# A graph layer's second x product in f32r parts, with the node stage's turns reordered

## What was changed

The x product of block 1 takes x in two f32r parts: `xh`, a rounded copy by ScalarE, and `xl = x - xh`, by GpSimd. The weights are split once into `wxh` and `wxl`. Three f32r products (high by high, high by low, low by high) stand for one f32 product. Block 0 keeps f32.

GpSimd's turn starts with the powers; then come the low part, which waits for tg of the same turn, and x+beta directly behind it, and then the gathers and the copy of the row numbers. The second power is done for two pairs at once. On VectorE the aggregates move one turn later, between rhn and npre; shift moves from lag -5 to -7; the one-hot test moves behind x_new. ScalarE does last_norm and squares at the end of its turn, and the squares go to `xn` and no longer to `yy`.

```diff
+        wxh, wxl = sb("wxh", [P, KC, G3], f32r), sb("wxl", [P, KC, G3], f32r)
+        xh, xl = sb("xh", [P, QU, D], f32r), sb("xl", [P, QU, D], f32r)
...
-            node_turns(sp, ((store_y, -7), (load_counts, 3), (load_x, 3), (load_rows, 2)), first=-3, last=7)
+            node_turns(sp, ((store_y, -8), (load_counts, 3), (load_x, 3), (load_rows, 2)), first=-4, last=8)
...
+                def x_lo(q, u):
+
+                    if not isinstance(q, int) or q >= 5:
+                        pool.wait_ge(S["n_tg"], q - 3)
+                    pool.wait_ge(S["n_xh"], q + 1)
+                    need(pool, S["n_mm"], q - QU + 1)
+                    nc.gpsimd.tensor_tensor(out=xl[:, u, :], in0=xts[:, u, D:2 * D], in1=xh[:, u, :].bitcast(f32),
+                                            op=ALU.subtract).then_inc(S["n_xl"], 1)
+
                 def add_beta(q, u):
-
-                    pool.wait_ge(S["n_a1"], min(q + 2, PAIRS) if isinstance(q, int) else q + 2)
...
                 def inv_std2(q, u):
-                    pool.wait_ge(S["n_v2"], q + 1)
-                    need(pool, S["n_y"], q - QU + 1)
-                    nc.gpsimd.tensor_tensor(out=rs2[:, u, :], in0=ve2[:, u, :], in1=halves[:, 0:2], op=ALU.pow)\
-                        .then_inc(S["n_r2"], 1)
-
-                node_turns(pool, ((gather_rows, 4), (inv_std1, -2), (inv_std2, -5), (add_beta, -2)), first=-4, last=5)
+                    if u % 2 == 1:
+                        pool.wait_ge(S["n_v2"], q + 1)
+                        need(pool, S["n_y"], q - QU + 1)
+                        nc.gpsimd.tensor_tensor(
+                            out=rs2[:, u - 1:u + 1, :].rearrange("p q h -> p (q h)"),
+                            in0=ve2[:, u - 1:u + 1, :].rearrange("p q h -> p (q h)"),
+                            in1=halves[:, :], op=ALU.pow).then_inc(S["n_r2"], 1)
+
+                node_turns(pool, ((inv_std1, -2), (inv_std2, -5), (x_lo, 1), (add_beta, -2), (gather_rows, 4), (copy_rows, 5)), first=-5, last=5)
...
+            nc.scalar.activation(wxh[:, :, :], whh[:, :, :], ACT.Copy).then_inc(wx_hi, 1)
+            act.wait_ge(wx_lo, 1)
...
+            def x_hi(q, u):
+                act.wait_ge(got_xt[u], 16 * (nth(q, u) + 1))
+                need(act, S["n_mm"], q - QU + 1)
+                nc.scalar.activation(xh[:, u, :], xts[:, u, D:2 * D], ACT.Copy).then_inc(S["n_xh"], 1)
...
-            node_turns(act, ((last_norm, -6), (tanh, -1), (gates0, 0), (mean_scale, 1), (squares, -4), (gates1, 0)), first=-1, last=7)
+            node_turns(act, ((tanh, -1), (gates0, 0), (mean_scale, 1), (x_hi, 2), (gates1, 0), (last_norm, -7), (squares, -4)), first=-2, last=7)
...
+            dve.wait_ge(wx_hi, 1)
+            nc.vector.tensor_tensor(wxl[:, :, :], whh[:, :, :], wxh[:, :, :].bitcast(f32), ALU.subtract).then_inc(wx_lo, 1)
...
-            node_turns(dve, ((gated_h, -1), (n_input, -1), (var_eps2, -5), (residual, -4), (one_hot, 2), (minus_mean, -4),
-                             (subtract_n, -1), (z_diff, -1), (x_new, -1), (scale_gamma, -3), (stats1, -1), (shift, -5),
-                             (aggregate1, -1), (var_eps1, -1)), first=-2, last=5)
+            node_turns(dve, ((gated_h, -1), (aggregate1, -2), (n_input, -1), (shift, -7), (var_eps2, -5), (var_eps1, -2), (residual, -4), (minus_mean, -4),
+                             (subtract_n, -1), (z_diff, -1), (x_new, -1), (one_hot, 2), (scale_gamma, -3), (stats1, -1)),
+                       first=-2, last=7)
...
-                for c in range(KC):
-                    last = mm(o[:, h, 0, :], xts[:, u, (2 * h + c) * P:(2 * h + c + 1) * P], whh[:, c, 0:2 * D],
-                              False, c == KC - 1, True)
-                last.then_inc(S[f"n_g{h}"], 1)
+
+                def with_x(to, n0, n1):
+                    for c in range(KC):
+                        if h == 0:
+                            last = mm(to, xts[:, u, c * P:(c + 1) * P], whh[:, c, n0:n1], False, c == KC - 1, True)
+                        else:
+                            hi, lo = (t[:, u, c * P:(c + 1) * P] for t in (xh, xl))
+                            mm(to, hi, wxh[:, c, n0:n1], False, False, True)
+                            mm(to, hi, wxl[:, c, n0:n1], False, False, True)
+                            last = mm(to, lo, wxh[:, c, n0:n1], False, c == KC - 1, True)
+                    return last
+
+                with_x(o[:, h, 0, :], 0, 2 * D).then_inc(S[f"n_g{h}"], 1)
                 mm(o[:, h, 1, D:2 * D], ones[:, :], bias_hn[:, :], False, False, True)
```

More of the change, by code:

```diff
@@ L165, in gnn_layer @@
         idx_ready, w1_hi, w1_ready = sem("idx_ready"), sem("w1_hi"), sem("w1_ready")
+        wx_hi, wx_lo = sem("wx_hi"), sem("wx_lo")
         b2_ready, wc_mm, wc_hi, wc_lo = sem("b2_ready"), sem("wc_mm"), sem("wc_hi"), sem("wc_lo")
@@ L190, in gnn_layer @@
         names = ("n_oh n_sg0 n_sg1 n_sc0 n_sc1 n_g0 n_g1 n_mm n_rz0 n_rz1 n_rhn n_npre n_tanh n_diff n_xb n_zd n_xn"
-                 " n_s1 n_a1 n_v1 n_r1 n_tg n_u n_nm2 n_sq2 n_v2 n_r2 n_nmr n_y").split()
+                 " n_xh n_xl n_s1 n_a1 n_v1 n_r1 n_tg n_u n_nm2 n_sq2 n_v2 n_r2 n_nmr n_y").split()
         S = {n: sem(n) for n in names}
@@ L353, in load_x @@
             def load_x(q, u):
+                need(sp, S["n_xl"], q - QU + 1)
                 need(sp, S["n_mm"], q - QU + 1)
@@ L416, in copy_rows @@
                 def copy_rows(q, u):
[L417 to L420, removed]
+                    if u % 2 == 0 and not summed:
+                        need(pool, S["n_oh"], q - QU + 2)
+                        nc.gpsimd.tensor_copy(rows_now[:, 2 * u:2 * u + 4], slot_row[:, bass.ds(2 * q, 4)])\
+                            .then_inc(idx_now, 1)
                 def gather_rows(q, u):
                     if u % 2 == 0 and not summed:
-                        copy_rows(q, u)
+                        pool.wait_ge(idx_now, 2 * E_TURNS + duo(q, u))
                     for h in range(2):
@@ L589, in squares @@
                 need(act, S["n_v2"], q - QU + 1)
-                need(act, n_stored[u], 16 * nth(q, u))
                 for h in range(2):
-                    last = nc.scalar.activation(yy[:, u, h * D:(h + 1) * D], uu[:, u, h * D:(h + 1) * D], ACT.Square,
+                    last = nc.scalar.activation(xn[:, u, h * D:(h + 1) * D], uu[:, u, h * D:(h + 1) * D], ACT.Square,
                                                 bias=nm2[:, u, h:h + 1], accum_out=sq2[:, u, h:h + 1])
@@ L916, in x_new @@
                 dve.wait_ge(S["n_zd"], q + 1)
+                need(dve, S["n_sq2"], q - QU + 1)
                 nc.vector.tensor_tensor(xn[:, u, :], zd[:, u % 2, :], nt[:, u % 2, :], ALU.add).then_inc(S["n_xn"], 1)
@@ L945, in var_eps2 @@
                 dve.wait_ge(S["n_sq2"], q + 1)
-                need(dve, S["n_r2"], q - QU + 1)
                 nc.vector.tensor_scalar(ve2[:, u, :], sq2[:, u, :], 1.0 / D, EPS_LN, ALU.mult, ALU.add)\
@@ L950, in shift @@
             def shift(q, u):
-                dve.wait_ge(S["n_r2"], q + 1)
+                dve.wait_ge(S["n_r2"], duo(q, u))
                 need(dve, S["n_y"], q - QU + 1)
@@ L1125, in node_products @@
             def node_products(q, u, h):
-                pe.wait_ge(got_xt[u], 16 * (nth(q, u) + 1))
+                if h == 0:
+                    pe.wait_ge(got_xt[u], 16 * (nth(q, u) + 1))
+                else:
+                    pe.wait_ge(S["n_xl"], q + 1)
                 pe.wait_ge(S[f"n_sc{h}"], q + 1)
                 o = pn[u % 2]
-                for c in range(KC):
-                    last = mm(o[:, h, 0, :], xts[:, u, (2 * h + c) * P:(2 * h + c + 1) * P], whh[:, c, 0:2 * D],
-                              False, c == KC - 1, True)
-                last.then_inc(S[f"n_g{h}"], 1)
+                def with_x(to, n0, n1):
+                    for c in range(KC):
+                        if h == 0:
+                            last = mm(to, xts[:, u, c * P:(c + 1) * P], whh[:, c, n0:n1], False, c == KC - 1, True)
+                        else:
+                            hi, lo = (t[:, u, c * P:(c + 1) * P] for t in (xh, xl))
[4 more added lines that the diff above has]
+                with_x(o[:, h, 0, :], 0, 2 * D).then_inc(S[f"n_g{h}"], 1)
                 mm(o[:, h, 1, D:2 * D], ones[:, :], bias_hn[:, :], False, False, True)
[L1134 to L1137, removed]
+                return with_x(o[:, h, 1, D:2 * D], 2 * D, G3)
             def products0(q, u):
```

## What the kernel has to compute

```python
h = jnp.concatenate([x[row], x[col]], axis=-1)
msgs = jax.nn.silu(h @ W1.T + b1) @ W2.T + b2
agg = jax.ops.segment_sum(msgs, row, num_segments=n_nodes)
agg = agg / (cnt + 1e-08)
gi = agg @ w_ih.T + b_ih
gh = x @ w_hh.T + b_hh
i_r, i_z, i_n = jnp.split(gi, 3, axis=-1)
h_r, h_z, h_n = jnp.split(gh, 3, axis=-1)
r = jax.nn.sigmoid(i_r + h_r)
z = jax.nn.sigmoid(i_z + h_z)
n = jnp.tanh(i_n + r * h_n)
x_new = (1.0 - z) * n + z * x
# layer norm of x_new with gamma and beta, then layernorm(x + that)
```

## Baseline

| what | value |
|---|---|
| median of three runs | 2348.32 us |
| the profiled execution | 2347.51 us, its span 2345.8 us |
| PE (TensorE matmul) busy | 2251.9 us, 96% |
| DVE (VectorE) busy | 2050.6 us, 87% |
| ACT (ScalarE) busy | 1500.1 us, 64% |
| POOL (GpSimd) busy | 1445.6 us, 62% |
| PE busy in the node stage, 1400 to 1800 us | 393.90 of 400 us |
| DVE busy there | 378.61 of 400 us |
| ACT and POOL busy there | 304.23 and 299.88 of 400 us |

### Its profile

How to read it: one execution, slowest core, us unless ns; L and a number is a source line. 1 busy time by engine, 2 the same in 40 slices (tenths; PEclk the granted TensorE clock), 3 DMA queues, 4 the chain that set the end, 5 groups by cost and what they waited for, 6 DMA issues and landing times.

```text
span 2345.8 us, 47200 instructions
## 1 busy us (share of the span) xinstructions
PE 2251.9 (96%) x10032; PEld 1602.9 (68%) x10032; DVE 2050.6 (87%) x6521; ACT 1500.1 (64%) x2961; POOL 1445.6 (62%) x1479
## 2 busy tenths in 40 slices
PE   5999999999999996999999999999999999999995
PEld 3888888888888885666666666666666666666663
DVE  5888888888888885799999999999999999999998
ACT  2545545445455453577777777777777777777776
POOL 4444444444444432577777777777777777777774
PEclk9999999999999998999999999999999999999998
DMA  4766766676667665566667666666666766666663
GB/s 137 243 243 245 249 244 243 245 249 244 243 245 249 243 235 211 198 228 227 224 222 228 228 231 219 225 218 225 218 222 224 224 219 223 226 222 225 219 220 112
DMA packets 200157, 527.51 MB, mean 225 GB/s; under 512 B 52392, under 2 KB 61248, under 8 KB 200128
## 3 DMA queue, kind: packets, MB, share of 16 engines
q1 hardware_dynamic: 124024, 320.32, 39.0%
q0 software_dynamic: 75264, 206.47, 27.2%
q10 hardware_dynamic: 840, 0.40, 0.1%
HBM read 475.16 MB, written 206.78 MB: 291 GB/s over the span
## 4 chain that ended last, share of the span: by engine, by line
PE 38%; DVE 25%; POOL 16%; issue 16%; DVEq 2%; DMA 1%; POOLq 1%; ACT 0%; SPq 0%; ACTq 0%
PE banks L980 35%; POOL rs L446 6%; POOL mg L373 5%; PE banks L996 4%; DVE zd L911 3%; DVE xn L917 3%; DVE st L958 3%; POOL rs L454 3%; DVE rhn L894 3%; DVE diff L906 3%; DVE tg L922 2%; POOL xb L439 2%; DVE oh L885 2%; DVE ag L964 2%; DVE uu L933 2%
## 5 line engine op out<-in xcount | busy, mean ns | idle before, releaser
L980 PE MATMUL banks<-whh,xts 128*128 128x512 f32 (+1 forms) x3136 | 1089.6, 486 | 0.0
L980 PEld LDWEIGHTS banks<-whh,xts 128*128 128x128 f32 x3136 | 552.2, 190 | 312.6 <-issue 281.9
L373 POOL DMA_INDIRECT mg<-messages,rows_now x392 | 468.2, 1194 | 171.5 <-issue 80.2
L373 POOL DMA_INDIRECT xsrc<-in_x,src_now x196 | 186.8, 953 | 390.9 <-PE banks L996 385.4
L439 POOL TENSOR_TENSOR xb<-xs,betab 128x512 f32<-128x512 f32 x196 | 250.5, 1278 | 198.3 <-DVE ag L964 198.3
L980 PE MATMUL banks<-mg,oh 128*128 128x512 f32 (+1 forms) x1568 | 323.3, 348 | 36.4 <-DVE npre L900 17.9
L508 ACT ACTIVATE msg<-banks 128x512 fp32r<-128x512 f32 (+1 forms) x392 | 192.3, 491 | 248.5 <-PE banks L980 220.0
L571 ACT ACTIVATE banks<-banks,rcount 128x768 f32<-128x768 f32 x392 | 326.4, 871 | 33.0 <-PE banks L980 23.3
L980 PEld LDWEIGHTS banks<-mg,oh 128*128 128x128 f32 x1568 | 253.8, 189 | 127.0 <-issue 75.1
L583 ACT ACTIVATE yy<-uu,nmr,rs 128x256 f32<-128x256 f32 x392 | 214.0, 593 | 168.9 <-DVE nmr L953 168.8
L685 DVE TENSOR_TENSOR msg<-banks,msg 128x512 fp32r<-128x512 f32 (+1 forms) x392 | 199.9, 551 | 100.3 <-ACT msg L508 100.3
(11 more groups left out here) (134 smaller groups left out, 4142.4 us busy)
## 6 DMA issues: line engine op xcount, KB each, us to landing
messages<-msg SPq DMA_DIRECT2D x196, 772.0 KB, 3.3
xts<-in_xt SPq DMA_DIRECT2D x196, 256.0 KB, 6.6
xs<-in_x SPq DMA_DIRECT2D x196, 256.0 KB, 3.5
out_y<-yy SPq DMA_DIRECT2D x196, 256.0 KB, 3.6
near<-tile_blocks SPq DMA_DIRECT2D x49, 128.0 KB, 4.4
mg<-messages,rows_now POOLq DMA_INDIRECT x392, 7.7
xsrc<-in_x,src_now POOLq DMA_INDIRECT x196, 3.9
xdst<-in_x,dst_now POOLq DMA_INDIRECT x196, 3.0
```

What stands on the lines that cost most here:

```text
L373: nc.gpsimd.indirect_dma_start(out=dst_tile, out_offset=None, in_=rows, in_offset=bass.IndirectOffsetOnAxis(ap=table, axis=0), bounds_chec ...
L980: return nc.tensor.matmul(out_, lhsT, rhs, start=start, stop=stop, skip_group_check=skip)
```

## On the chip

Faster: a run takes 1.7% less time than it did.

| | before | changed kernel |
|---|---|---|
| median | 2347.65 us (4 runs, 2345.4 to 2348.96) | 2308.45 us (4 runs, 2299.15 to 2311.27) |
| ratio | | 0.9828, 95% interval 0.9805 to 0.9851 |
| profiled execution | 2347.51 us, span 2345.8 | 2299.15 us, span 2297.3 |

The change makes the kernel 1.7% faster, 39 us by the medians. The predicted time was 2287 us with a range of 2262 to 2326 us. The profiled execution was the fastest of the four; the other three took 2306.20, 2310.71 and 2311.27 us, and no profile of those exists.

A forecast was written before the change was run, and what follows sets the result against it. The prediction took TensorE and VectorE, both nearly full, with GpSimd's wait every second turn, to bound the node stage; 0.33 us less in 196 turns, 65 us, minus some 4 us for setup and tail, gave 2287 us, range 2262 to 2326.

The forecast's parts named there:

- GpSimd's two powers in every second turn set the turn before: Node stage before the change: every second turn GpSimd does both powers, 1.47 and 0.70 us, and VectorE's shift waits; mean turn 7.06 us.
- TensorE's turn is 6.94 us and its halves 2.7: Node stage before the change: TensorE's turn 6.94 us, of which segment sum 1.48 us and two halves with x 2.7 each.
- Twelve f32r matmuls take 2.35 us with the bias product: TensorE's second half with x: twelve f32r matmuls replace eight f32 passes, about 2.2 us, with bias product 2.35 instead of 2.7.
- TensorE turn of 6.55 us: Node stage after the change: TensorE's turn comes to about 6.55 us with the second half in f32r.
- VectorE's turn comes to 6.6 to 6.7 us: Node stage after the change: aggregates fill the gap between rhn and npre, waits for shift, aggregates and variance go; 6.6 to 6.7 us.
- GpSimd comes to 6.5 us and ScalarE to 6.4: Turns after the change: GpSimd about 6.5 us with one 1.47 us power and the low part, ScalarE about 6.4 with one more copy.
- Coupling leaves 6.73 us a turn: Node stage: four engines between 6.4 and 6.7 us, coupled, give about 6.73 us a turn, 0.33 us less.
- It ends slower if the gathers land too late for the one-hot test or if the low part slows VectorE over the shared memory path: Node stage, sign of a loss: either makes a turn 7.15 us, about 2370 us in all; chance of slower 0.09.
- Setup and tail cost 4 us: Outside the turns: splitting the weights in the setup and a longer tail cost some 4 us.
- the 65 us from the turns: Node stage: 0.33 us less a turn in 196 turns saves 65 us.

## Looking back

### Why the time fell inside the range, and which steps were wrong

**The cause of the measured outcome.** The gain comes from the new order of the engines' turns, not from the f32r parts. With the new order and f32 in both blocks the kernel took 2296.7 us, 50 us less than before; TensorE was then busy 400.00 of 400 us, at 6.79 us a turn instead of 7.05. Which of the moves brings the 50 us was not run apart. With the f32r parts in the old order it took 2375.6 us, 29 us more than before. With both it takes 2308.45 us: in the changed kernel the parts cost 10 to 12 us by the medians. They shorten TensorE's turn by 0.49 us, but more than that was given back in two places behind GpSimd's row, the low part (`xl = x - xh`) and x+beta, one behind the other. The gathers start behind that row and land too late for the one-hot test: with them ahead of the row the kernel took 2280.3 us. And VectorE's shift, an operation on 128x2 elements, is held until the row ends: with half of x+beta left out, so that this addition took 0.73 us for 1.28, the kernel took 2268.3 us, with hardly a late landing and the shift no longer held.

**GpSimd's two powers in every second turn set the turn before: borne out in part, not shown.** The prediction read 7.06 us from the chain; the count from the first to the last turn gives 7.050. The wait of the shift for the second power, 16.6 us from 1000 to 2200 us, is gone after the change. But it is 0.10 us a turn, and the new order took 0.26 us from the turn. What the batched power is worth without the rest of the new order was not run.

**TensorE's turn is 6.94 us and its halves 2.7: the first is off.** The engine's own f32 turn is 6.79 us, as the run with the new order and f32 in both blocks showed, in which it never waited. The turn read from the timeline thus held 0.15 us of waiting; by the waits of the kernel before it was for npre (16.8 us from 1000 to 2200 us). A busy share of 98% had hidden that, since the ends of matmuls are modelled.

**Twelve f32r matmuls take 2.35 us with the bias product: they take 2.21.** The pace of the segment sum's f32r matmuls was a fair guide. The prediction's TensorE turn of 6.55 us is by these figures, as an estimate, 6.79 - 0.49 = 6.30 us, so TensorE had more to spare than was said. On f32, the Trainium skill, page "FP8 and Floating Point Precision", section "TensorE Precision Notes", says that true FP32 takes four passes; the trace agrees: an f32 product of 512 columns appears as two matmuls whose weight loads start 0.43 us apart, 0.86 us in all, and f32r products of 512 columns start 0.23 us apart (1604.43, 1604.66, 1604.89), about a quarter.

**VectorE's turn comes to 6.6 to 6.7 us: it holds.** With half of x+beta left out on GpSimd and VectorE's work whole, the turn was 6.617 us.

**GpSimd comes to 6.5 us and ScalarE to 6.4: both too high.** ScalarE was busy for 334.87 of 400 us in the changed kernel, 5.7 us a turn, and waited for npre in most of the rest. GpSimd waited 98.8 of 1200 us for tg, 0.56 us a turn. The low part, put at half of x+beta's 1.28 us, took 0.73 us, and the two kinds of powers took 1.34 and 1.11 us for 1.47. By these waits ScalarE's own turn is at most 5.7 us and GpSimd's 6.2, both estimates. So not four engines were near 6.73 us, but one, VectorE.

**Coupling leaves 6.73 us a turn: this is the step that failed.** The profiled execution of the changed kernel has 6.779 us, and the median of the executions is 9 us longer still. The prediction summed GpSimd's operations to 6.5 us and found them below VectorE's 6.7, which left out where in the turn they stand. Tied to tg, low part and x+beta end 2.2 us behind tg (1603.02 and 1600.83 in the timeline of the changed kernel), and VectorE reaches its shift 1.9 us behind it. From the end of the shift at 1603.03 to the end of the next tg at 1607.60 VectorE needs 4.57 us; with the 2.2 us that is 6.77 us, the turn. That this row, and not VectorE's work, sets the pace was shown by taking 0.27 us of statistics away from VectorE: the time stayed at 2307.5 us and the shift grew from 0.245 to 0.512 us.

**It ends slower if the gathers land too late for the one-hot test or if the low part slows VectorE over the shared memory path.** Both happened, and together they cost 40 us, without turning the change into a loss. With the gathers ahead of the row 28 of the 40 us came back, 17 of them between the profiled executions; the other 12 are left for the held shift. The numbers of the first: in the changed kernel the second gather of a pair starts at 1604.84 us, the one-hot tests of that pair at 1612.89, 8.05 us later, and landings from 1000 to 2200 us took 5.6 us at least, 7.5 in the median and 9.5 at most. In the median a gather is in time; 22 times in that stretch a test waited. The prediction had the median of 7.5 us and didn't set it against the new distance.

On the second, the Trainium skill, page "SBUF — State Buffer", section "Who interferes with whom", says that VectorE and GpSimd share a port pair by an exclusive lock: a VectorE instruction with two SBUF inputs contends with a GpSimd instruction that reads SBUF, and one with at most one SBUF input, outside the two-port modes, does not. The traces here agree beside the addition: the shift, with two SBUF inputs, ended with it, and statistics, rhn, aggregates and npre kept their times of 0.41, 0.67, 0.16 and 0.66 us. The one-hot tests, with one tile as input, were held by it too when they stood at the end of VectorE's turn (1.55 us instead of 0.60); whether they ran in a two-port mode no run here shows. Beside GpSimd's powers, which work on 128x4 elements, tg, with two SBUF inputs, kept its 0.48 us and wasn't held.

**Setup and tail cost 4 us: it holds**, with 4.2 us at the start of the node stage and 0.2 us behind it.

So the direction and the range hold, with the credit in the wrong place: the new order alone brought 50 us, and the parts took back 10 to 12, where the prediction had counted on them to let the turn fall. The gain was put down in good part to TensorE's shorter work and was the order's, and the 65 us from the turns were 52.9 us in the profiled execution.

### What to carry to other kernels

When a change gives one engine's time to another, look at where in the turn the new work stands and what is queued behind it, not only at the sum of the engine that takes it: 0.73 us on GpSimd, within its budget, delayed each gather and one 128x2 operation, and took back the 0.49 us that TensorE had gained. Of two changes made together, run each alone; here one was worth 50 us and the other, as placed, cost 10 to 12. Before an operation on VectorE is believed to set the turn, shorten it: if a tiny neighbour grows by the same amount, the engine was being held. Then look at when the next operation starts, as a longer duration alone can cost nothing.

### What the runs showed of the hardware that was not expected

- VectorE can be held inside an instruction, and the profile counts it as busy time. A 128x2 product took 0.15 us alone and 0.51 us in the mean beside GpSimd's addition (with VectorE's statistics halved), and ended within 0.03 us of the addition's end in each turn; two 126x128 comparisons took 1.55 us instead of 0.60 and ended 0.08 us behind it.
- A longer duration doesn't always cost anything. In the changed kernel another 128x2 operation of VectorE, the negated mean (nm), took 0.45 us in 85 of 177 turns, where it takes 0.16 us in the kernel before. It ended 0.03 to 0.05 us ahead of the end of GpSimd's gather instruction, yet VectorE's next operation started 0.10 us after its start in the mean of all turns, just as with the gathers ahead of the row, where it took 0.17 us. A turn of the changed kernel:

```profile
1609.93 1.26 POOL L378 DMA_INDIRECT mg<-messages,rows_now  x1 [0.16 <-DVE ve L971]
...
1610.70 0.45 DVE L966 TENSOR_SCALAR nm<-usum 128x2 f32<-128x2 f32 x1
1610.78 0.69 DVE L929 TENSOR_TENSOR diff<-xs,nt 128x512 f32<-128x512 f32 x1
```

- GpSimd's small operations vary with their place in the turn: the copy of 128x4 row numbers took 0.18 us in the kernel before and 0.19 us with the gathers ahead of the row, but 0.53 us in the mean in the changed kernel. What makes it longer was not tested.
- Executions of the same kernel differed more where the gathers landed late: four executions lay within 12 us in the changed kernel, within 3.4 us with the gathers ahead of the row, and within 2.9 us with the new order and f32 products. That the landings are the cause is argued from these spreads, not shown.
